# Count blocks of a graph stage turned by DMA transpose inside SBUF instead of by TensorE and ScalarE

**Profile.** One profiled execution on the slowest core, in us unless ns is written; L12 is line 12 of the kernel. 1 busy time (PEld: TensorE's weight loads), 2 busy tenths in 40 slices (PEclk: granted clock), 3 DMA queues, 4 the chain that ended last, 5 costly groups with the idle time before them and its releaser, 6 DMA issues. The chain is left out here.

```text
span 1308.9 us, 19342 instructions
## 1 busy us (share of the span) xinstructions
PE 1142.1 (87%) x7143; PEld 776.1 (59%) x7143; DVE 800.9 (61%) x1434; ACT 660.1 (50%) x806; POOL 194.7 (15%) x185
## 2 busy tenths in 40 slices
PE   5894768888889999999993999999995499999995
PEld 3562345555656666666662455555553488888885
DVE  5975999999888788787664243434324723333331
ACT  3562999888878777777640444444532011111110
POOL 3556010000000000000000000000000054444421
PEclk9996999999999999999995999999997789999998
DMA  7123598677665355444425364644323085455510
GB/s 256 65 89 101 148 288 208 190 188 150 154 130 119 90 128 114 106 97 91 87 41 165 129 211 176 221 167 159 130 105 120 7 335 187 176 185 162 188 71 14
DMA packets 255113, 188.08 MB, mean 144 GB/s; under 512 B 154147, under 2 KB 238372, under 8 KB 254896
## 3 DMA queue, kind: packets, MB, share of 16 engines
q1 hardware_dynamic: 191600, 100.36, 28.5%
q0 software_dynamic: 11984, 46.72, 10.7%
q10 hardware_dynamic: 51440, 39.79, 9.3%
HBM read 65.61 MB, written 85.20 MB: 115 GB/s over the span
## 5 line engine op out<-in xcount | busy, mean ns | idle before, releaser
L751 ACT CAST counts<-win_ps 128x980 f16<-128x980 f32 (+1 forms) x311 | 294.5, 979 | 77.8 <-PE win_ps L832 75.0
L832 PE MATMUL win_ps<-col_hot,src_hot 128*128 128x245 f16 x1258 | 193.7, 278 | 37.3 <-ACT counts L751 25.6
L1515 PE MATMUL down<-wd,HT 128*128 x896 | 203.5, 381 | 0.0
L1354 PE MATMUL r_up<-r_xT,w 128*128 128x512 f32 x416 | 197.2, 599 | 0.0
L649 DVE TENSOR_TENSOR col_hot<-cols,codes 128x1960 f16<-128x1960 f16 x164 | 192.2, 1172 | 0.0
L1515 PEld LDWEIGHTS down<-wd,HT 128*128 128x128 f32 x896 | 166.8, 191 | 20.6
L832 PEld LDWEIGHTS win_ps<-col_hot,src_hot 128*128 128x128 f16 x1258 | 114.0, 99 | 104.7 <-issue 28.3
L843 PE MATMUL dst_ps<-counts,v1p 128*128 128x384 f16 (+1 forms) x914 | 175.4, 314 | 0.6 <-DVE counts L664 0.6
L1492 ACT COPY HT<-e_tps 128x512 f32<-128x512 f32 x56 | 32.8, 585 | 255.1 <-PE e_tps L1503 255.1
L765 ACT COPY turned_back<-win_ps 128x1536 f16<-128x1536 f16 (+3 forms) x108 | 137.7, 1275 | 44.8 <-PE win_ps L859 43.1
L883 PE MATMUL src_ps<-turned_back,v1p 128*128 128x512 f16 (+3 forms) x600 | 156.6, 366 | 0.6 <-DVE sumT L673 0.6
(11 more groups left out here) (193 smaller groups left out, 1220.7 us busy)
## 6 DMA issues: line engine op xcount, KB each, us to landing
rows<-r_work SPq DMA_DIRECT2D x26, 1024.0 KB, 4.0
wd<-in_Wd SPq DMA_DIRECT2D x8, 1024.0 KB, 7.3
X<-in_x SPq DMA_DIRECT2D x13, 512.0 KB, 8.0
residual<-X SPq DMA_DIRECT2D x13, 512.0 KB, 2.8
r_work<-residual SPq DMA_DIRECT2D x13, 512.0 KB, 5.3
rows<-r_work SPq DMA_DIRECT2D x13, 512.0 KB, 3.4
kept<-counts ACTq DMA_DIRECT2D x1, 4416.0 KB, 13.7
kept<-counts ACTq DMA_DIRECT2D x1, 4128.0 KB, 14.3
```

The source lines that it names most:

```text
L751: last = nc.scalar.copy(counts[:, band % 2, :, at:at + full * WIN].rearrange("p h (w r) -> p h w r", r=WIN), win_ps[:, n % 2, 0:full, 0:WC ...
L832: last = nc.tensor.matmul(win_ps[:, n % 2, w, 0:WCOL], src_hot[:, b % HOTS, pair, :, half], col_hot[:, b % HOTS, pair, :, half], start=Tru ...
L1354: last = nc.tensor.matmul(up[:, j % 2, :], w1[:, k, j * P:(j + 1) * P], xT[:, k, :], start=(k == 0), stop=(k == K1 - 1))
L1515: last = nc.tensor.matmul(down[:, n % 3, 0:D], HT[:, n % 3, j, :], wd[:, j, ds(e * D, D)], start=(j == 0), stop=(j == KH - 1))
```

**Old kernel.**

| | before |
|---|---|
| median of 3 runs | 1311.65 us (1311.12 to 1312.58) |
| profiled execution, its own time | 1311.01 us |
| span of the profile | 1308.9 us |
| TensorE busy | 1142.1 us (87%) |
| VectorE busy | 800.9 us (61%) |
| ScalarE busy | 660.1 us (50%) |
| GpSimd busy | 194.7 us (15%) |
| DMA transposes `turned<-kept` | 108, first issued at 157.5 us, last at 681.2 us |
| band 8 stored to DRAM (its blocks follow) | issued at 349.16 us |

**Task.**

```python
edge_index_t = jnp.stack([src, dst], axis=1)
x = x + _L0_gnn_ref(_layernorm(x, axis=-1), edge_index_t, ...)
x = x + _L0_ffn_ref(_layernorm(x, axis=-1)[None], ...)[0]
...
def _L0_gnn_ref(verts, edges, w0_w, w0_b, w1_w, w1_b):
    verts_w0 = verts @ w0_w.T + w0_b
    verts_w1 = verts @ w1_w.T + w1_b
    src = jnp.concatenate([edges[:, 1], edges[:, 0]])
    dst = jnp.concatenate([edges[:, 0], edges[:, 1]])
    neighbor_sums = jax.ops.segment_sum(verts_w1[src], dst, num_segments=verts.shape[0])
    pad = verts_w0.shape[1] - neighbor_sums.shape[1]
    return verts_w0 + jnp.pad(neighbor_sums, ((0, 0), (0, pad)))
```

**Patch.** In bands 8 and later every block with an odd number is turned by a DMA transpose from `counts` to its slot of `turned_back`, both in SBUF, on the same SyncE queue as the fetches; the slot has another order of dimensions for such a block. TensorE's transposes and ScalarE's copy of these blocks fall away, and so do their turns in the PSUM buffers. The transpose of a block is issued after the fetch of the block six later, and waits until VectorE has added the block and TensorE has used the slot. ScalarE waits for the landed transposes before it overwrites a band's `counts`.

```diff
--- before.py
+++ after.py
@@ -71,6 +71,7 @@
 DIAG_USED = 8
 PIECES = 5
 PIECES_AFTER = 2
+DMA_FROM = 8
 
 
 def at_tile(band):
@@ -81,6 +82,16 @@
 def codes_in(band):
 
     return [] if band + 1 == BANDS else list(range(at_tile(band) + 1, at_tile(band + 1) + 1))
+
+
+def by_dma(c):
+
+    return BLOCKS[c][0] >= DMA_FROM and c % 2 == 1
+
+
+def turned_by_dma(slot, to):
+
+    return sum(by_dma(c) for c in range(slot, to, RING))
 
 
 def pieces_upto(band, i):
@@ -112,10 +123,12 @@
             if i == DIAG_AFTER and band >= 0:
                 item("diagonal", band)
             while band >= 0 and (c - BLOCKS_TO[band]) * PIECES < pieces_upto(band, i):
-                item("block", c)
+                if not by_dma(c):
+                    item("block", c)
                 c += 1
         while c < to:
-            item("block", c)
+            if not by_dma(c):
+                item("block", c)
             c += 1
     return numbers
 
@@ -567,14 +580,19 @@
 
         edge_in = [sem(f"edge_in{s}") for s in range(RING)]
         turned_in = [sem(f"turned_in{s}") for s in range(FETCHED)]
+        back_in = [sem(f"back_in{s}") for s in range(RING)]
         kept_out = [sem("kept_out0"), sem("kept_out1")]
         code_own, code_ok, hot_ok, item_ok, item_read = (sem("code_own"), sem("code_ok"), sem("hot_ok"), sem("item_ok"),
                                                          sem("item_read"))
         added, diag_added, src_ok, src_added, dst_ok, dst_added = (sem("added"), sem("diag_added"), sem("src_ok"),
                                                                    sem("src_added"), sem("dst_ok"), sem("dst_added"))
         end_own, count_ok, total_ok, more_ok = sem("end_own"), sem("count_ok"), sem("total_ok"), sem("more_ok")
-        used = [*turned_in, *kept_out, code_own, code_ok, hot_ok, item_ok, item_read,
+        used = [*turned_in, *back_in, *kept_out, code_own, code_ok, hot_ok, item_ok, item_read,
                 added, diag_added, src_ok, src_added, dst_ok, dst_added, end_own, count_ok, total_ok, more_ok]
+
+        def turned_slot(c):
+
+            return back[:, c % RING, :, :, :].rearrange("p k t l -> p (k t l)").rearrange("p (t k l) -> p t k l", t=BLOCK, k=CT)
 
         def halves(n):
 
@@ -593,6 +611,15 @@
 
                 @block.sync
                 def _(sp):
+                    def turn_back(c):
+
+                        band, t, n = BLOCKS[c]
+                        sp.wait_ge(added, c + 1)
+                        if c >= RING:
+                            sp.wait_ge(src_ok, c - RING + 1)
+                        sp.dma_start_transpose(turned_slot(c)[:, 0:n, :, :].rearrange("p t k l -> p (t k) l"),
+                                               counts[:, band % 2, t:t + n, :]).then_inc(back_in[c % RING], 16)
+
                     for c in range(len(BLOCKS)):
                         band, t, n = BLOCKS[c]
                         wide = tiles_in(band) * P
@@ -603,6 +630,11 @@
                             sp.wait_ge(kept_out[b % 2], (b // 2 + 1) * 16)
                         sp.dma_start_transpose(turned[:, c % FETCHED, 0:n, 0:wide],
                                                kept[band * BN:band * BN + wide, t * P:(t + n) * P]).then_inc(turned_in[c % FETCHED], 16)
+                        if c >= FETCHED and by_dma(c - FETCHED):
+                            turn_back(c - FETCHED)
+                    for c in range(len(BLOCKS) - FETCHED, len(BLOCKS)):
+                        if by_dma(c):
+                            turn_back(c)
                     again(sp)
 
                 @block.gpsimd
@@ -743,6 +775,9 @@
                         act.wait_ge(item_ok, n + 1)
                         if i == 0 and band >= 2:
                             act.wait_ge(kept_out[band % 2], (band // 2) * 16)
+                            for s in range(RING):
+                                if turned_by_dma(s, BLOCKS_TO[band - 1]):
+                                    act.wait_ge(back_in[s], 16 * turned_by_dma(s, BLOCKS_TO[band - 1]))
                         whole = min(QUAD_W, windows_in(band) - i * QUAD_W)
                         full = whole if (i * QUAD_W + whole) * WIN <= tiles_in(band) * P else whole - 1
                         at = i * QUAD_W * WIN
@@ -796,10 +831,12 @@
                             if i == DIAG_AFTER and band >= 0:
                                 read_diagonal(band)
                             while band >= 0 and (c - BLOCKS_TO[band]) * PIECES < pieces_upto(band, i):
-                                read_block(c)
+                                if not by_dma(c):
+                                    read_block(c)
                                 c += 1
                         while c < to:
-                            read_block(c)
+                            if not by_dma(c):
+                                read_block(c)
                             c += 1
                         if n:
                             keep(band + 1)
@@ -875,13 +912,16 @@
                         band, t, n = BLOCKS[c]
                         nt = tiles_in(band)
                         if half == 0:
-                            pe.wait_ge(item_read, ITEMS["block", c] + 1)
+                            if by_dma(c):
+                                pe.wait_ge(back_in[c % RING], 16 * turned_by_dma(c % RING, c + 1))
+                            else:
+                                pe.wait_ge(item_read, ITEMS["block", c] + 1)
                             if c >= 2:
                                 pe.wait_ge(src_added, c - 1)
                         for j in range(half * nt, half * nt + nt):
                             k, part = j // PARTS, j % PARTS
                             last = nc.tensor.matmul(src_ps[:, c % 2, 0:n * P], v1p[:, part, band * CT + k, :],
-                                                    back[:, c % RING, k, 0:n, :], start=(j == 0), stop=(j == PARTS * nt - 1))
+                                                    turned_slot(c)[:, 0:n, k, :] if by_dma(c) else back[:, c % RING, k, 0:n, :], start=(j == 0), stop=(j == PARTS * nt - 1))
                         if half:
                             last.then_inc(src_ok, 1)
 
@@ -906,7 +946,9 @@
                             nonlocal done
                             _, t, count = BLOCKS[c]
                             half = -(-count // 2)
-                            if which == 0:
+                            if which == 0 and by_dma(c):
+                                pe.wait_ge(added, c + 1)
+                            elif which == 0:
                                 turn_block(c)
                             if which in (1, 3) and c >= LAG_BACK:
                                 to_sources(c - LAG_BACK, which // 3)
```

**Forecast.** The prediction took TensorE to bound the graph stage from 350 to 665 us. 1311.65 less 20 (two thirds of 30) plus 2 for the last band gave about 1294 us, 8 in 10 between 1284 and 1385 us.

**Outcome.** The kernel now needs 1.6% less time.

The changed kernel takes 1290.59 us (1289.69 to 1291.40, 4 runs) beside 1311.38 us: a ratio of 0.984 (95% interval 0.9823 to 0.9857), 20.8 us less.

A forecast was written before the change was run, and what follows sets the result against it.

The forecast's parts named there:

- What bounds the stage: Graph stage, 350 to 665 us: runs at TensorE's pace, busy 96.16 of 100 us between 500 and 600.
- What falls away: Bands 8 to 15: twelve transposes, 0.84 us of TensorE, from each of about 36 blocks, giving 30 us.
- ScalarE's copies are off the path: ScalarE loses 1.44 us a block, 52 us in all, but only its wait for these transposes lay on the path.
- A third lost to mutual waits: Bands: VectorE's small slack in the first ones and mutual waits elsewhere leave two thirds of the gain, 20 us.
- The DMA transposes have room: SyncE's queue: 42 transposes, each 1.40 us of SyncE, landing 4.0 us after issue, with about 14 us available.
- The rival: SyncE's queue: a transpose from SBUF in small pieces holds it 8 us, adding 90 us, about 1400 us; slower 0.41.
- The last band gives back 2 us: Last band: its 1-tile blocks go by faster than a transfer can, so 2 us of the gain is given back.

**Why the prediction was right on the time, and where its steps missed.**

The kernel went from 1311.38 to 1290.59 us; 1294 us had been forecast.

**The main cause.** In bands 8 to 15, the stretch from the store of band 8 to the copy of the last band's diagonal, TensorE sets the pace, and the change takes from it both work and a place in a queue. It executes 408 transposes fewer, and those blocks no longer take turns in the two PSUM buffers that they share with the quads, the matmuls that build the count matrix. The stretch fell from 323.5 to 295.1 us: 24.4 us of TensorE's busy time and 4.1 us of its idle time. With one transpose and a copy of one column left per block, so that the turns stayed, the stretch took 310.0 us: TensorE's idle time was 21.5 us instead of 11.8. So about 13.5 of the 28.5 us came with the transposes even with the turns kept, and the other 15 only when the turns went too (9.7 us of them idle time, 5.3 us TensorE's busy time around the one transpose left per block). Turns cannot go while TensorE transposes into PSUM, so a kernel without the turns but with the transposes was not possible, and the two parts are known only in this order.

**What bounds the stage: right.** The prediction took TensorE as the bound, by 96.16 busy of 100 us. It was, and it stayed so: 98.15 of 100 us after the change. Only in band 8 was VectorE the fuller one after the change, 48.54 of 50 us against 46.05.

**What falls away: nearly right.** The forecast was 36 blocks of twelve transposes, 0.84 us each, 30 us. It was 408 transposes, not 432, as the last block of some bands is shorter; at 61.7 / 882 = 0.070 us each that is 28.5 us, and 28.5 us is what the stretch lost. That equality is partly luck: the busy time fell by 24.4 us, and the idle time made up the rest.

**ScalarE's copies are off the path: right.** With the copies cut to one column and the transposes kept, the stretch took 322.7 us instead of 323.5, although ScalarE had 40 us less to do. With TensorE's transposes gone and only the turns left, the full copies cost 1.4 us.

**A third lost to mutual waits: wrong.** The prediction kept 20 us of the 30 in the bands, as waits between engines would take the rest. This term was off by 8.5 us. It had looked at engines only. The wait that grows when TensorE has less to do is that of a quad for its PSUM buffer, and it hangs on the turned block's own turn between two quads, which the change removes: with an almost empty turn left there TensorE's idle time rose by 5.6 us over the kernel before, and with the turn gone it fell by 4.1 us. VectorE, feared as the limit of band 8, rose to 48.54 of 50 us, and TensorE's idle time in that window still fell, from 5.7 to 4.0 us.

**The DMA transposes have room: right in the bands.** Taken from the fetches out of DRAM, a cost of 1.40 us of SyncE and 4.0 us to landing was forecast. Out of SBUF it was 1.70 and 4.4 us (medians). One block was added from 541.37 us on, its transpose was issued at 543.83 us and TensorE read it from 555.22 us on, 12.9 us after the end of the addition; 14 us had been forecast. No read of such a block shows among TensorE's waits from 350 to 600 us. The rival, a transpose out of SBUF in many small pieces that holds SyncE for 8 us, did not come: the longest took 3.40 us.

**The last band gives back 2 us: right in kind, mis-sized, it was 7.0 us.** The forecast said that blocks of one tile go by faster than a transfer can, and it counted the room on SyncE's queue (8.3 us for a pair of blocks) in the wide bands only. In the last band of the kernel before a block goes by in about 1.1 us, and it is read back two blocks after its turn. A DMA transpose there lands 3.2 to 5.3 us after its issue. The first three were also issued 1.6, 3.2 and 5.2 us after their block had been added, as two fetches and a transpose keep SyncE for about 4.1 us and a pair of narrow blocks took TensorE 2.2 us. Each transpose moved all three tile columns of its block although one is used (393 KB for 131 KB); what a narrower one would give was not tried. TensorE stopped four times, 6.4 us in all, and just after the second stop its granted clock fell: 0.57 of full speed from 655 to 659 us and 0.50 from 656 to 658 us, that is the level of 1.2 GHz and not that of 2.4. Of the 7.0 us, 6.0 us are idle time of TensorE and 1.0 us is busy time. With the last band left to TensorE and ScalarE the kernel took 1282.33 us and the last band 20.0 us; with the DMA in the last band alone the kernel before took 1318.78 us and its last band 27.3 us. With each transpose ahead of the fetch that is due on SyncE's queue the kernel took 1289.52 us, the last band 26.6 us and the stops 6.3 us in all.

```profile
643.61:655.00 11.39, 6.61 (x72) 4.56 (x72) 7.91 (x17) 2.02 (x4) 0.00 (x0) 1.00 0.56 126
655.00:659.00 4.00, 3.80 (x24) 2.59 (x24) 1.34 (x3) 0.59 (x1) 0.00 (x0) 0.57 0.97 73
```

These are windows of the last band in the changed kernel: start:end, length, busy us (and instructions) of TensorE's matmuls, its weight loads, VectorE, ScalarE and GpSimd, then granted clock, DMA share and GB/s. In the second, TensorE is busy for 3.80 of 4 us at the lower clock.

**The time was right because two misses were opposite:** 8.5 us too little in the bands, 5.0 us too little given back in the last band. They leave 3.5 us, and the forecast was 3.4 us too high.

The run with each transpose ahead of the fetch looks as if the queue did not matter, but its trace shows more. The third read of a turned block started 2.0 us earlier, counted from the start of the last band. From there to the last such read TensorE took 7.90 us at a mean granted clock of 0.79, where the changed kernel took 6.29 us at 1.00: the spell at the lower clock had moved behind the last long stop.

What stays open is how the 7.0 us divide among the wait on SyncE's queue, the landing, the width of the transposes and the lower clock. Every run with DMA transposes in the last band had two fetches between one of them and the next, and the full width. There may also be a loop: by the code VectorE's additions come behind sums that wait for TensorE's late reads, and the next transpose waits for its addition; this was argued, not tested.

**What to carry to other kernels.**

Work that passes through a shared ring of two buffers costs its place in the ring as well as its engine time: here 15 of 28.5 us needed the turn itself to go. Before discounting a gain for waits between engines, ask whether the change also removes what they wait on. A transfer that hides behind wide blocks need not hide behind narrow ones: compare the wait in the queue (here 1.6 to 5.2 us) plus the landing (3.7 us from the issue in the median) with the lead of each stretch. Where the lead is shorter, leave the stretch out, which gave the last band its 7.0 us back here, and look first whether the transfer carries more than the stretch uses.

**What the runs showed of the hardware.**

A DMA transpose of up to 128x1536 f16 within SBUF held SyncE for 1.70 us and landed after 4.4 us (medians), hardly more than a fetch with transpose out of DRAM in the same kernel (1.41 and 4.2 us). It is not cheap for the DMA engines, though: their busy share in bands 8 to 15 went from 0.48 of 323.5 us to 0.80 of 295.1 us, 81 us more for 36 transposes, so about 2.2 us of all 16 engines each. They move 408 tiles of 32 KB, 13.4 MB (SyncE's queue moved 25.57 MB in the bands before and 38.94 MB after), which makes an estimated 166 GB/s of busy time, if the other transfers' packets took no longer than before. The Trainium skill, in "Advanced Engine Details and Errata", section "X-Bar Transpose (TRN2)", expects 350 to 400 GB/s of such a transpose; the rows here give less than half, and the measurement decides for this shape and load. At 0.88 busy in band 8 there is little room for more of them.

The kernel issues both kinds of transposes from SyncE. The Trainium skill, in "DMA: Bandwidth & Descriptors", section "Silent corruption: two transposing streams in flight at once", wants transposes of two different streams kept apart in time; no run here has a second stream.
